# Inner values and expert orders of a fused layer in one PSUM bank, and weight subtractions moved between engines

## The edit

- The inner values of shared units go from VectorE to a PSUM bank, HS, in place of the SBUF tiles th; the transposed inner values of the expert slots (HT) lie in the same bank. The tanh still goes to th.
- To free that bank, the transposed keys (KT) share the bank of the products that are transposed back (YT), the third tile's keys lie in DN0, and each of the two transposes waits until VectorE has read the other.
- ScalarE's tanh of unit n no longer waits for the low half of unit n-2, but for its inner values; `unit_hi` of a turn's last unit moves ahead of most of the expert's pieces.
- GpSimd subtracts the third and fourth shared gate-and-up weights (`shared_gu_lo(2)` and `(3)`); ScalarE first writes the scaled weights in place for it (`shared_gu_ws`). VectorE in turn subtracts the weights of expert E-2.
- VectorE accumulates finished tiles ahead of the statistics of the next tile, and several steps at the start are put in another order.

```diff
-        KT, YT, XT, LG = bank("KT"), bank("YT"), bank("XT"), bank("LG")
+        YT, XT, LG, HS = bank("YT"), bank("XT"), bank("LG"), bank("HS")
...
-        HT = YT
+        KT, HT = YT, HS
+
+        def kt(t):
+            return DN[0] if t == 2 else KT
...
+            def shared_gu_lo(s):
+                raw, base = (4 + s) * UW, sh_base(s)
+                pool.wait_ge(sh_gu_ws, s - SU // 2 + 1)
+                for k in range(2):
+                    half = GUW // 2
+                    ins = nc.gpsimd.tensor_tensor(split(base, GUW + k * half, half), span(wall, raw + k * half, half),
+                                                  split(base, k * half, half), ALU.subtract)
+                ins.then_inc(sh_late_lo, 1)
...
             second_product(2)
-
-
-            shared_d_lo(0)
             first_product(3)
             second_product(3)
             quotient(2)
+            shared_d_lo(0)
             norm(4, 0, agg1, norm1, k_rdy)
-            pool.wait_ge(nd, 4)
+            shared_gu_lo(2)
+            shared_d_lo(1)
             norm(2, 1, agg2, norm2, xn_rdy)
-            shared_d_lo(1)
             norm(5, 0, agg1, norm1, k_rdy)
+            shared_gu_lo(3)
...
-            for k in range(3):
-                expert_lo(E - 2, k)
...
             def unit_tanh(n, par, row):
                 act.wait_ge(gu, n + 1)
-                wait_from(act, h_lo, n - 1)
+                wait_from(act, h_rdy if n < N_EXP + 2 else h_lo, n - 1)
...
-                nc.scalar.activation(hx[par][:, 0:IE], th[par][:] if n < N_EXP else HT[:, 0:IE],
+                nc.scalar.activation(hx[par][:, 0:IE], HS[:, 0:IE] if n < N_EXP else HT[:, 0:IE],
...
+            def shared_gu_ws(s):
+
+                raw = span(wall, (4 + s) * UW, GUW)
+                act.wait_ge(sh_gu_hi, s + 1)
+                nc.scalar.activation(raw, raw, ACT.Copy, scale=scale(SHARED, S_GU)).then_inc(sh_gu_ws, 1)
...
                 if hi_e is not None:
-                    for k in range(4):
+                    expert_piece(hi_e, 0)
+                if ws_e is not None:
+                    expert_piece(ws_e, 4)
+                unit_hi(n + 3, 1)
+                if hi_e is not None:
+                    for k in range(1, 4):
                         expert_piece(hi_e, k)
                 if ws_e is not None:
-                    expert_piece(ws_e, 4)
                     expert_piece(ws_e, 5)
...
                 wait_from(pe, kp1, t)
-                transposes(KT, kb, HC, k_t)
+                if t != 2:
+                    wait_from(pe, x1_rdy, t - 1)
+                transposes(kt(t), kb, HC, k_t)
...
                 wait_from(pe, x1_rdy, t)
+                pe.wait_ge(kp1, min(t + 2, B))
                 transposes(YT, wkv(t, 3), HC, y_t)
...
                     router(i - 2, 2 + sum(a < i for a in SQUARED_IN))
+
+                def beside_1():
                     if i + 1 < B:
                         keys_t(i + 1)
...
-                TT(wkv(t, 1), KT[:], growth[:], ALU.subtract).then_inc(kp1, 1)
+                TT(wkv(t, 1), kt(t)[:], growth[:], ALU.subtract).then_inc(kp1, 1)
...
-                STT(th[par][:], th[par][:], scale(row, KAPPA), GU[par][:, IE:2 * IE], ALU.mult,
+                STT(HS[:, 0:IE] if n < N_EXP else th[par][:], th[par][:], scale(row, KAPPA), GU[par][:, IE:2 * IE], ALU.mult,
                     ALU.mult).then_inc(h_rdy, 1)
...
-                TT(hx[par][:, IE:2 * IE], th[par][:] if n < N_EXP else HT[:, 0:IE], hx[par][:, 0:IE],
+                TT(hx[par][:, IE:2 * IE], HS[:, 0:IE] if n < N_EXP else HT[:, 0:IE], hx[par][:, 0:IE],
                    ALU.subtract).then_inc(h_lo, 1)
...
-            reciprocals(2, 0, 2)
+            reciprocals(2, 0, HC)
             hidden(0, 0, SHARED)
             shared_gu_lo(1)
-            reciprocals(2, 2, 2)
...
             hidden(2, 0, SHARED)
-            shared_gu_lo(2)
             reciprocals(3, 0, 2)
...
                 residual_and_stats(i - 1)
-                if i == LAG + 1:
-                    shared_gu_lo(3)
+                if j % 2 == 0:
+                    accumulate(j - 2)
+                    accumulate(j - 1)
                 if i + 2 < B:
                     first_stats(i + 2)
...
                 reciprocals(i, 0, 1)
-                if j % 2 == 0:
-                    accumulate(j - 2)
-                    accumulate(j - 1)
                 hidden(n + 1, 1, SHARED)
...
             hidden_lo(n, 0)
+            last_expert_lo(E - 2, 0)
+            last_expert_lo(E - 2, 1)
             dve.wait_ge(ids_t, 1)
```

More of the change, by code:

```diff
@@ L184, in build @@
         xe = [kb[:, :].bitcast(F16), xnb[:, :].bitcast(F16)]
-        KT, YT, XT, LG = bank("KT"), bank("YT"), bank("XT"), bank("LG")
+        YT, XT, LG, HS = bank("YT"), bank("XT"), bank("LG"), bank("HS")
         GU = [bank("GU0"), bank("GU1")]
         DN = [bank("DN0"), bank("DN1")]
-        HT = YT
+        KT, HT = YT, HS
+        def kt(t):
+            return DN[0] if t == 2 else KT
         small_ld, x_ld, c_ld, e_ld = sems("small_ld x_ld c_ld e_ld")
         sh_ld = sems("sh_ld0 sh_ld1 sh_ld2 sh_ld3")
-        sh_gu_hi, sh_gu_lo, sh_d_hi, sh_d_ws, sh_d_lo = sems("sh_gu_hi sh_gu_lo sh_d_hi sh_d_ws sh_d_lo")
+        sh_gu_hi, sh_gu_lo, sh_gu_ws, sh_late_lo, sh_d_hi, sh_d_ws, sh_d_lo = sems("sh_gu_hi sh_gu_lo sh_gu_ws sh_late_lo sh_d_hi sh_d_ws sh_d_lo")
         xn_st, out_st = sems("xn_st out_st")
@@ L311, in load_expert @@
                 if e >= 2:
-                    sp.wait_ge(sh_gu_lo, SU)
+                    sp.wait_ge(sh_gu_lo, SU // 2)
+                    sp.wait_ge(sh_late_lo, SU // 2)
                     sp.wait_ge(sh_d_lo, SU)
@@ L521, in _ @@
             norm(2, 0, agg1, norm1, k_rdy)
+            quotient(1)
             norm(0, 1, agg2, norm2, xn_rdy)
-            quotient(1)
             scales(1, SHARED)
@@ L569, in _ @@
             turns(turn, LAG + 1)
-            scatter(B - 4)
             for buf, pattern in ((iotaj, [[1, NSLOT]]), (own_pads, [[0, (NSLOT + 1) // RESULTS], [P, RESULTS]])):
@@ L574, in _ @@
             norm(B - 1, 1, agg2, norm2, xn_rdy)
+            scatter(B - 4)
             expert_lo(E - 3, 0)
             scatter(B - 3)
+            scales(E, E - 2)
+            scatter(B - 2)
             expert_lo(E - 3, 1)
             expert_lo(E - 3, 2)
-            scales(E, E - 2)
-            scatter(B - 2)
             scatter(B - 1)
@@ L731, in expert_piece @@
                     act.wait_ge(scale_step, e * SCALE_STEPS + (3 * SCALE_STEPS + 1))
-                    wait_from(act, w_lo, e)
+                    if e < E - 1:
+                        wait_from(act, w_lo, e)
+                    else:
+                        act.wait_ge(last_lo, 1)
                 if k < 3:
@@ L752, in _ @@
             d_square(2)
-            first_norm(2)
             gu_square(3)
             d_square(3)
+            first_norm(2)
+            expert_square(0, 0)
             second_norm(0)
+            both_exps(2)
             act_hi(0)
-            both_exps(2)
-            for k in range(3):
-                expert_square(0, k)
             shared_gu_hi(0)
@@ L764, in _ @@
             act_hi(1)
+            first_norm(3)
             shared_gu_hi(1)
-            first_norm(3)
-            shared_d_split(0)
+            expert_square(0, 1)
             both_exps(3)
             unit_tanh(0, 0, SHARED)
-            shared_gu_hi(2)
+            shared_d_split(0)
             unit_hi(0, 0)
             unit_tanh(1, 1, SHARED)
+            shared_gu_hi(2)
+            shared_gu_ws(2)
+            unit_hi(1, 1)
+            shared_d_split(1)
             first_norm(4)
+            unit_tanh(2, 0, SHARED)
             router_out(1)
-            shared_d_split(1)
-            unit_hi(1, 1)
             second_norm(2)
-            unit_tanh(2, 0, SHARED)
             unit_hi(2, 0)
-            both_exps(4)
-            first_norm(5)
             unit_tanh(3, 1, SHARED)
@@ L786, in _ @@
             shared_gu_hi(3)
+            shared_gu_ws(3)
+            both_exps(4)
+            first_norm(5)
+            unit_hi(3, 1)
+            expert_square(0, 2)
             def turn(i, j, sq_e, hi_e, ws_e, lo_e):
                 n = j * SU
-                unit_hi(n - 1, 1)
                 unit_tanh(n, 0, SHARED)
@@ L832, in _ @@
             n = N_EXP - 3 * SU
-            unit_hi(n - 1, 1)
             unit_tanh(n, 0, SHARED)
+            router_out(B - 2)
             second_norm(B - 1)
-            router_out(B - 2)
             expert_square(E - 2, 0)
@@ L840, in _ @@
             expert_square(E - 2, 1)
+            unit_hi(n + 1, 1)
             expert_square(E - 2, 2)
-            unit_hi(n + 1, 1)
             act_hi(B - 1)
@@ L845, in _ @@
             expert_piece(E - 3, 4)
+            unit_hi(n + 2, 0)
             expert_piece(E - 3, 5)
-            unit_hi(n + 2, 0)
             unit_tanh(n + 3, 1, SHARED)
+            unit_hi(n + 3, 1)
             n = N_EXP - 2 * SU
```

(60 more changed lines are left out.)

## What the kernel has to compute

```python
# x: (16, 128, 512); the memory of the scan is per channel
x = x + _wkv(w, u, layernorm(x), ctx)          # recurrence over 128 steps
h = layernorm(x)
probs = softmax(h @ gate_w.T)                  # 8 experts, the top 2 of each row
...
g = einsum(h, expert_gate_w); u = einsum(h, expert_up_w)      # 256 inner values per expert
moe = sum over the top 2 of  prob * (silu(g) * u) @ expert_down_w
sh  = silu(h @ shared_gate_w.T) * (h @ shared_up_w.T) @ shared_down_w.T   # 1024 inner values
out = x + moe + sigmoid(h @ shared_expert_gate_w.T) * sh
```

## The kernel as it stood

| what | value |
|---|---|
| median of the timed runs | 590.62 us |
| the profiled execution, its own time | 590.7 us |
| its span in the trace | 588.8 us |
| PE busy | 484.0 us (82%) |
| DVE busy | 437.7 us (74%) |
| POOL busy | 345.4 us (59%) |
| ACT busy | 277.5 us (47%) |

### Profiler output for the unedited kernel

How to read it: one execution, slowest core, us unless ns; L and a number is a source line. 1 busy time by engine, 2 the same in 40 slices (tenths; PEclk the granted TensorE clock), 3 DMA queues, 4 the chain that set the end, 5 groups by cost and what they waited for, 6 DMA issues and landing times.

```text
span 588.8 us, 11209 instructions
## 1 busy us (share of the span) xinstructions
PE 484.0 (82%) x3293; PEld 319.8 (54%) x3293; DVE 437.7 (74%) x954; ACT 277.5 (47%) x534; POOL 345.4 (59%) x422
## 2 busy tenths in 40 slices
PE   0126828999899799899797998899999999999980
PEld 0025615766676677576575666555555555555530
DVE  5968787898989989989989677558665666666650
ACT  4687335357376375384573465543332323332320
POOL 5964346755857848848858264642455755565332
PEclk9999768999999999899899999999999999999995
DMA  7961111021322314213230501043547866766452
GB/s 284 409 255 37 40 32 36 20 90 38 127 91 73 131 50 159 76 56 127 72 125 7 162 20 48 2 127 73 103 85 140 146 113 114 128 119 111 89 72 36
DMA packets 25932, 59.21 MB, mean 101 GB/s; under 512 B 6314, under 2 KB 6314, under 8 KB 24338
## 3 DMA queue, kind: packets, MB, share of 16 engines
q0 software_dynamic: 9824, 20.90, 20.0%
q1 hardware_dynamic: 16050, 37.59, 17.9%
HBM read 37.83 MB, written 20.65 MB: 99 GB/s over the span
## 4 chain that ended last, share of the span: by engine, by line
PE 34%; DVE 24%; issue 12%; ACT 8%; DMA 6%; POOL 2%; SPq 1%; POOLq 0%; ACTq 0%; DVEq 0%
PE GU L956 13%; PE GU L995 6%; PE DN L971 6%; PE DN L1011 5%; DMA out<-wall,cb 5%; DVE hx L1313 3%; DVE wall L1192 3%; PE XT L902 3%; DVE st L1195 2%; DVE wall L1185 2%; ACT wall L736 2%; DVE th L1306 2%; DVE th L1308 1%; ACT wall L658 1%; PE YT L902 1%
## 5 line engine op out<-in xcount | busy, mean ns | idle before, releaser
L995 PE MATMUL GU<-xt,wall 128*128 128x256 f16 x1536 | 193.1, 279 | 4.8 <-DVE xt L1217 2.4
L995 PEld LDWEIGHTS GU<-xt,wall 128*128 128x128 f16 x1536 | 153.0, 101 | 40.3 <-issue 5.2
L1011 PE MATMUL DN<-wall,hx 128*128 128x512 f16 x384 | 100.0, 399 | 28.5 <-DVE xb L1320 16.1
L614 POOL DMA_INDIRECT out<-wall,cb x39 | 62.0, 1590 | 81.5 <-SPq L386 39.6
L683 ACT ACTIVATE th<-GU,scl 128x256 f32<-128x256 f32 x103 | 48.5, 471 | 107.3 <-PE GU L995 58.3
L1011 PEld LDWEIGHTS DN<-wall,hx 128*128 128x128 f16 x384 | 36.9, 101 | 69.5 <-issue 25.3
L1313 DVE TENSOR_TENSOR hx<-th,hx 128x256 f16<-128x256 f32 x64 | 47.6, 744 | 27.2 <-ACT hx L692 26.3
L1306 DVE SCALAR_TENSOR_TENSOR th<-th,GU 128x256 f32<-128x256 f32 x103 | 41.9, 407 | 31.4 <-ACT th L683 31.1
L956 PE MATMUL GU<-wall,kb 128*128 x240 | 61.4, 379 | 0.2 <-issue 0.2
L956 PE MATMUL GU<-wall,xnb 128*128 x228 | 58.5, 379 | 0.4 <-DVE xnb L1516 0.4
L971 PE MATMUL DN<-wall,hx 128*128 x234 | 56.9, 379 | 1.0 <-DVE hx L1313 1.0
(11 more groups left out here) (164 smaller groups left out, 809.1 us busy)
## 6 DMA issues: line engine op xcount, KB each, us to landing
wall<-wgu SPq DMA_DIRECT2D x12, 1024.0 KB, 7.7
wall<-wd SPq DMA_DIRECT2D x12, 512.0 KB, 8.5
out<-xb SPq DMA_DIRECT2D x20, 256.0 KB
xb<-x SPq DMA_DIRECT2D x16, 256.0 KB, 2.9
cb<-ctx_t SPq DMA_DIRECT2D x16, 256.0 KB
xn_rows<-xnb SPq DMA_DIRECT2D x16, 256.0 KB
xb<-xn_rows,cb POOLq DMA_INDIRECT x39
out<-wall,cb POOLq DMA_INDIRECT x39
```

The costliest lines, as they stand in the source:

```text
L614: pool.indirect_dma_start(out, bass.IndirectOffsetOnAxis(ap=idsa[:, j:j + 1], axis=0), ye[j % RESULTS], None, compute_op=ALU.add).then_inc ...
L995: ins = nc.tensor.matmul(GU[n % 2][:, g * 2 * P:(g + 1) * 2 * P], gate_up(sh_base(u // 2), wp, c)[:, f:f + P], xt_pair(n // PU * 2, xp, c) ...
L1011: ins = nc.tensor.matmul(DN[a][:], hx[n % 2][:, hp * IE + a * P:hp * IE + (a + 1) * P], down(sh_base(u // 2), wp, u % 2), start=u == 0 and ...
```

## Expected

TensorE and VectorE were taken to bound the shared stage together. Terms 16.1 + 8.1 + 4 - 6 - 1 gave 21 us off, taken as 19 because some waits return: 571.5 us, range 559 to 585.

## Measured

The edit saved 4.1% of the run time.

The kernel after takes 564.62 us (median of four runs, 564.34 to 566.40), the kernel before 590.21 us in runs on the same chip. The ratio is 0.9588, with a 95% interval of 0.9558 to 0.9618: 25.6 us, or 4.1%, off. The span of the profiled execution falls from 588.8 to 562.5 us. In the two later sets of runs, from which the experiments come, the kernel before took 588.87 and 588.98 us, so a comparison of times from different sets is good to about 1.3 us.

What follows compares the result with a forecast made beforehand.

Steps and rivals of the forecast that it cites:

- inner values in PSUM: Shared stage: 64 low-half subtractions drop from 744 to 424 ns, 20 us of VectorE; TensorE's 8.1 us of low-half waits go.
- such a move of the conflict: Shared stage, slower case: SBUF conflicts merely move and the shared bank costs about 2 us a turn more; about 598 us.
- The early accumulation: Shared stage: accumulating ahead of the statistics, low-half subtraction and a reciprocal removes TensorE's seven waits for xb, 16.1 us.
- The weights moved to GpSimd: Start: two weight subtractions leave VectorE and one quotient no longer stands behind them; estimated 4 us off.
- The shared bank of keys and returned products: Each transpose into the shared bank waits for VectorE to read the other: half a microsecond in 12 turns, 6 us added.
- The end: Late: VectorE takes over the seventh expert's subtractions, 1 us added; the slot stage from 405 us keeps its pace.

## Looking back

### Why the range held, and which steps of the prediction missed

The prediction was 571.5 us, 559 to 585; the kernel takes 564.62 us, 25.6 us less than before instead of 19. The main mechanism was right. That the time came out within 7 us of the forecast is luck in part: one term had the wrong sign, and a cost that was not found and two gains that the sum left out made up for it.

**The main cause: inner values in PSUM.** The step said that VectorE's subtraction for the low half stands behind GpSimd's tensor operations when its input lies in SBUF, and that the PSUM bank ends this. That held, and it is the main cause of the 25.6 us. With the accumulation in its old order and all else of the change in place, the kernel takes 582.07 us with the inner values in SBUF and 564.54 with them in PSUM: 17.5 us. (With them in SBUF the tanh also has to wait for the low half again; that holds ScalarE 3.4 us in two waits.) With the accumulation moved ahead it takes 574.06 us with them in SBUF, 9.4 more than the whole change. The subtraction's median is the same for either place, 420 and 424 ns; from SBUF its longest took 2752 ns, from PSUM 426. The rule of the Trainium skill (SBUF — State Buffer, Who interferes with whom) is that a VectorE instruction with two SBUF inputs contends with a GpSimd instruction that reads SBUF, and that one with at most one such input, outside the modes in which VectorE uses two ports for one input, doesn't. The traces agree for this subtraction, as it read two SBUF tiles before and reads one now.

The price of the step was misread, though. It took 744 against 424 ns as what each of the 64 subtractions costs, 20 us of VectorE in all. The 744 is the mean of a median of 422 ns and of 17 that stood for up to 2.98 us. The subtraction did lose 21.2 us, but VectorE as a whole lost 10.9 of busy time (437.7 to 426.8), because other operations with SBUF inputs stand more than before; one of 16 elements a row went from 310 to 551 ns in the mean. The prediction had named such a move of the conflict as the way to a slower kernel. The move came in part, the slower kernel didn't.

**The early accumulation: right as a term, wrong as a cause of its own.** The step counted 16.1 us of TensorE's waits for the accumulation as removed by moving it ahead. The waits went but for one of 3.0 us, though not for that reason alone: with the accumulation put back late and the inner values in PSUM the kernel takes 564.54 us, the same time, and TensorE waits 3.8 us for it from 110 to 330 us. Late accumulation costs 8.0 us only while the inner values lie in SBUF (582.07 against 574.06). There the long wait is a standing subtraction seen a queue further on, and the two parts of the change removed it twice.

**The weights moved to GpSimd: wrong in sign.** The step gave 4 us for two weight subtractions that leave VectorE, together with a quotient that no longer stands behind them. With the two subtractions alone back on VectorE, and ScalarE spared the scaled weights that GpSimd needs, the kernel takes 555.48 us: the move costs 9.1 us. ScalarE writes the fourth weight's scaled values in 2.00 us, and GpSimd takes two pieces of 2.1 us for what VectorE does in 2.32 us, ahead of the products, the quotient and the transpose for which TensorE waited 10.7 us. During the third weight's subtraction and the GpSimd operation behind it, two VectorE operations of 16 and 8 elements a row took 2.04 and 2.03 us, where each takes 0.17 us in a later turn, and TensorE waited 4.5 us for what they made. The prediction priced what VectorE was rid of, and left out what GpSimd's chain and the conflict would pay. The Trainium skill (GPSIMD Engine Reference, 4.1 Engine selection) has an elementwise operation of two inputs at about half VectorE's speed on GpSimd; these rows give 4.21 against 2.32 us, a factor of 1.8 though VectorE's operation also scales, which agrees.

**ScalarE's order: missing from the sum.** The high half of each turn's last unit was moved ahead of most of the expert's weight pieces, and the prediction gave that nothing. With that order alone put back the kernel takes 574.48 us, 9.9 more. By the traces 2.8 us of it are lost by the 48th of the 64 shared units and 7.2 in the next twelve. Of these, 3.9 us are TensorE's busy time at a clock of 0.94 in place of 1.00, and 3.3 are idle time. VectorE waits up to 2.98 us there for the high half; but 2.9 us of TensorE's idle time stand behind one VectorE operation of two elements a row, which took 3.82 us beside two GpSimd operations. So the 9.9 us are not all the order's own price, and how they divide stays open.

**The clock: missing from the sum.** From the start of unit 8 to that of unit 56 the kernel gained 23.0 us. TensorE's idle time gave 17.8 of them (24.4 to 6.6 us). The other 5.2 are its busy time, 217.0 to 211.8 us for the same units, as the granted clock rose from 0.98 to 1.00. The sum had only waits.

**The shared bank of keys and returned products: no cost found.** The step took 6 us off for it. With the inner values in SBUF, and the freed bank given to the keys, the kernel takes 573.02 us against 574.06 with the bank shared: at most a microsecond, within the spread. From 110 to 330 us no wait of TensorE ended on VectorE's reading of that bank; before that one did, of 3.2 us, and the units start no later for it.

**The end: not isolated.** VectorE's two subtractions for the seventh expert were put at 1 us. The lead is 27.2 us at unit 56, 28.6 at the first slot and 26.1 well into the slots. This was not tried alone, and neither were the other orders at the start.

In the shared stage 16.1 + 8.1 - 6 = 18 us were predicted, and TensorE's idle time gave 17.8 from unit 8 to unit 56, but not by these terms: the shared bank took nothing, and 6.6 us of idle time were left. The clock made the rest of the 23.0. The start was predicted at 4 and gained 4.2 us, by unit 8, but as a balance: with the weights on VectorE unit 8 starts another 8.0 us earlier, so the rest of the change gained some 12 us there. Which of the other orders gained it was not isolated.

### What to carry to other kernels

Where VectorE reads two SBUF tiles beside a busy GpSimd, put one of them in PSUM, above all if other engines wait for the operation. Look for such places by the longest duration of a line and not by its mean or median, and look again afterwards, as the conflict can move to another operation. Before reordering work that waits, see whether it only queues behind an operation that stands: curing that one made the reordering worthless here. Moving work to GpSimd is priced by what stands behind it in GpSimd's own queue and by the small two-input operations of VectorE that it meets, and not by what VectorE sheds.

### What the hardware showed that was not expected

- The size of a VectorE operation gives no shelter: 8 elements a row took 2.03 us beside a GpSimd operation of 2.1 us.
- An operation with a single input can stand too: two elements a row, from one SBUF tile to another, took 3.82 us beside two GpSimd operations of 2.1 us each, in the kernel with ScalarE's order put back; its median is 0.17.
- The start that the trace records for the standing VectorE operation can lie ahead of GpSimd's: in the kernel before, the subtraction is recorded from 197.02 us and the GpSimd operation from 197.27 us, and yet the subtraction ended 0.3 us after it. All 17 that stood in that kernel ended 0.28 or 0.29 us after a GpSimd tensor operation. The recorded starts don't tell which of the two had to wait; the ends do.
- GpSimd stands too: in the run with the weights back on VectorE a GpSimd operation of one element a row beside the weight's subtraction of 2.32 us took 2.08 us, where it takes 0.23 us five microseconds later.
